# Attention stage of a four-layer kernel: the upper query tile's two key blocks share one 128x128 block per head in the softmax

**Profiler page.** The page is one execution under the profiler, slowest core; times in us unless marked ns, Lnnn a source line. Parts: engine busy times, 40 slices in busy tenths (PEclk is TensorE's granted clock), DMA queues, the critical chain, the costliest instruction groups (busy, mean ns, idle before and its releaser), DMA issues.

```text
span 1107.1 us, 18196 instructions
## 1 busy us (share of the span) xinstructions
PE 986.6 (89%) x5894; PEld 861.1 (78%) x5894; DVE 805.6 (73%) x1785; ACT 414.1 (37%) x1025; POOL 451.7 (41%) x633
## 2 busy tenths in 40 slices
PE   5899958999993889999998999999899999999876
PEld 4677736777773788888887888888788898888755
DVE  5767886656659867777775877777677777777676
ACT  5133354333324333333332333334233433333553
POOL 6965163111106643433433333433343343475452
PEclk9999969999996999999999999999999999999898
DMA  9410101111103001011011011011010010011002
GB/s 349 152 64 36 58 1 58 58 58 57 67 1 144 11 1 58 1 39 59 1 40 60 1 39 58 1 38 59 2 39 18 41 39 1 30 55 33 1 1 76
DMA packets 12046, 52.71 MB, mean 48 GB/s; under 512 B 1712, under 2 KB 2096, under 8 KB 8880
## 3 DMA queue, kind: packets, MB, share of 16 engines
q1 hardware_dynamic: 11952, 51.47, 13.0%
HBM read 49.37 MB, written 2.10 MB: 46 GB/s over the span
## 4 chain that ended last, share of the span: by engine, by line
PE 67%; DVE 18%; issue 8%; POOL 4%; ACT 2%; DMA 0%; DVEq 0%; ACTq 0%; SPq 0%; POOLq 0%
PE bank L1172 16%; PE bank L1174 16%; PE bank L1173 15%; PE bank L1277 5%; PE bank L1278 5%; DVE q_by_sin L1026 3%; PE bank L1440 2%; PE bank L1400 2%; PE bank L1283 2%; PE bank L1284 2%; DVE pT_lo L1030 2%; DVE q_by_cos L1021 2%; DVE stats L796 2%; DVE stats L811 1%; DVE xn_lo L832 1%
## 5 line engine op out<-in xcount | busy, mean ns | idle before, releaser
L598 POOL TENSOR_SCALAR probs<-probs,row_inv 128x128 f32<-128x128 f32 (+1 forms) x256 | 104.9, 433 | 140.0 <-DVE row_inv L1145 140.0
L557 POOL TENSOR_TENSOR qT<-q_by_cos,q_by_sin 128x512 f32<-128x512 f32 x64 | 82.5, 1290 | 194.8 <-DVE q_by_sin L1026 194.8
L736 ACT ACTIVATE probs<-probs,neg_max 128x128 f32<-128x128 f32 (+1 forms) x256 | 113.6, 445 | 97.5 <-DVE neg_max L1055 97.5
L1021 DVE TENSOR_TENSOR q_by_cos<-bank,cos_sin_T 128x512 f32<-128x512 f32 x64 | 44.2, 691 | 108.7 <-PE bank L1174 107.2
L1400 PE MATMUL bank<-ident,probs 128*128 128x128 f32 x384 | 60.8, 284 | 34.8 <-DVE pT_lo L1030 27.1
L1026 DVE TENSOR_TENSOR q_by_sin<-bank,cos_sin_T 64x512 f32<-64x512 f32 x128 | 88.2, 689 | 4.0
L722 ACT ACTIVATE pT_hi<-bank 128x512 fp32r<-128x512 f32 x96 | 57.2, 597 | 71.2 <-PE bank L1400 71.2
L1172 PE MATMUL bank<-xn_hi,qkv_odd_hi 128*128 128x256 f32 x256 | 74.7, 292 | 5.9 <-issue 5.9
L1047 DVE CUSTOM_DVE_ANT_0 probs<-bank,masks 128x128 f32<-128x128 f32 (+1 forms) x256 | 78.0, 351 | 1.5 <-PE bank L1440 0.5
L728 ACT ACTIVATE oT_hi<-bank 128x512 fp32r<-128x512 f32 x64 | 37.6, 588 | 109.7 <-PE bank L1174 109.6
L1400 PEld LDWEIGHTS bank<-ident,probs 128*128 128x128 f32 x384 | 44.4, 144 | 43.0 <-DVE pT_lo L1030 34.6
(11 more groups left out here) (182 smaller groups left out, 3308.5 us busy)
## 6 DMA issues: line engine op xcount, KB each, us to landing
f_raw<-f_w SPq DMA_DIRECT2D x14, 768.0 KB, 4.4
wo_raw<-a_wo SPq DMA_DIRECT2D x8, 1024.0 KB, 4.8
qkv_even_raw<-l_qkv SPq DMA_DIRECT2D x4, 1536.0 KB, 7.5
qkv_odd_raw<-l_qkv SPq DMA_DIRECT2D x4, 1536.0 KB, 6.7
lwo_even_raw<-l_wo SPq DMA_DIRECT2D x4, 1024.0 KB, 4.8
lwo_odd_raw<-l_wo SPq DMA_DIRECT2D x4, 1024.0 KB, 4.8
a_raw<-a_w SPq DMA_DIRECT2D x8, 320.0 KB, 3.1
x<-x_in SPq DMA_DIRECT2D x8, 256.0 KB, 4.5
```

The lines of the kernel that those rows point to most:

```text
L557: nc.gpsimd.tensor_tensor(qT[:, b % 2, :, 2 * j:2 * j + 2, :].rearrange("p t h c -> p h t c"), q_by_cos[:].rearrange("p (h t c) -> p h t c ...
L598: nc.gpsimd.tensor_scalar(probs[:, c], probs[:, c], row_inv[:, j:j + 1], 1.0, ALU.mult, ALU.mult).then_inc(probs_set, 1)
L736: nc.scalar.activation(probs[:, c], probs[:, c], ACT.Exp, bias=neg_max[:, j:j + 1], scale=SCALE, accum_out=row_sum[:, j:j + 1]).then_inc(e ...
L1021: nc.vector.tensor_tensor(by_cos, q, cos_sin_T[:, 0, None, :].to_broadcast([P, G // 2, 2 * P]), ALU.mult).then_inc(q_cos, 1)
```

**Timings so far.**

- median of three runs: 1109.57 us
- the profiled execution, its span: 1107.1 us
- TensorE matmul busy over the span: 986.6 us, 89%
- VectorE: 805.6 us, 73%
- ScalarE: 414.1 us, 37%
- GpSimd: 451.7 us, 41%
- chain of waits, by engine: TensorE 67%, VectorE 18%, issue 8%, GpSimd 4%, ScalarE 2%
- 900 to 950 us, in the attention stage: TensorE 48.24, VectorE 37.77, ScalarE 20.13, GpSimd 18.11 us of 50, granted clock 1.00

**Task.**

```python
q = (x @ wq).reshape(B, S, N_Q_HEADS, HEAD_DIM)      # S = 256, 32 heads of 128
k = (x @ wk).reshape(B, S, N_KV_HEADS, HEAD_DIM)     # 8 key heads, G = 4
v = (x @ wv).reshape(B, S, N_KV_HEADS, HEAD_DIM)
q, k = _rope(q, pos), _rope(k, pos)
scores = jnp.einsum('bqhgd,bshd->bhgqs', qg, k) * sm_scale
allowed = (j <= i) & (j > i - SLIDING_WINDOW)        # SLIDING_WINDOW = 128
scores = jnp.where(allowed[None, None, None], scores, neg)
attn = jax.nn.softmax(scores, axis=-1)
out = jnp.einsum('bhgqs,bshd->bqhgd', attn, v).reshape(B, S, N_Q_HEADS * HEAD_DIM)
return out @ wo
```

**Modification.** For the upper tile, VectorE copies the lower key block's scores over the upper block's masked columns (`copy_predicated`), and takes the maximum over that one block; the lower tile is masked and reduced for four heads at a time. ScalarE's exponentials read the upper tile's scores from PSUM and are 128 wide for all eight. The factor of the softmax moves into the rotation's table. GpSimd scales the probabilities in two instructions of 128x512 instead of eight. TensorE does two groups of four transposes instead of three. The turned block of the upper tile, high and low half, is then parted on GpSimd by four affine selects into the lower and upper key blocks, each with zeros where the other counts, and the product of the upper tile with V waits for these.

```diff
         bq = sb(ctx, "bq", [P, KV])
         fsc = sb(ctx, "fsc", [P, 2, FT])
         cos_sin = sb(ctx, "cos_sin", [P, 2, 2, D // 2])
-        masks = sb(ctx, "masks", [P, 2 * P])
+        later = sb(ctx, "later", [P, P])
         stats = sb(ctx, "stats", [P, TILES, 6])
...
                 u = 4 * g + b
+                w = u - 2
                 last_group = isinstance(g, int) and g == KV - 1
                 start = isinstance(u, int) and u == 0
+
+                def part_probs():
+
+                    for pT, block, sign, op in ((pT_hi, 2, -1, ALU.is_ge), (pT_lo, 2, -1, ALU.is_ge),
+                                                (pT_hi, 1, 1, ALU.is_gt), (pT_lo, 1, 1, ALU.is_gt)):
+                        if block == 2:
+                            wait_apart(pool, pT_hi_set if pT is pT_hi else pT_lo_set, 2 * w + 2)
+                        nc.gpsimd.affine_select(pT[:, block, :].rearrange("p (h c) -> p h c", h=G),
+                                                pT[:, 1, :].bitcast(F32).rearrange("p (h c) -> p h c", h=G),
+                                                pattern=[[0, G], [-sign, P]], compare_op=op, fill=0.0, base=0,
+                                                channel_multiplier=sign).then_inc(p_parted, 1)
 
                 def split_weights():
                     if first and b < 2:
...
                                             ALU.add).then_inc(k_rotated_set, 1)
                     rotate_q(1)
+                if third:
+                    part_probs()
                 if first and not start:
                     split_weights()
                 if last_group:
...
                 if second:
                     wait_apart(pool, row_inv_set, u)
-                    for j in range(2 * G):
-                        c = slice(j * P, (j + 1) * P) if j < G else slice((2 * j - G) * P, (2 * j - G + 2) * P)
-                        nc.gpsimd.tensor_scalar(probs[:, c], probs[:, c], row_inv[:, j:j + 1], 1.0,
-                                                ALU.mult, ALU.mult).then_inc(probs_set, 1)
+                    for t in range(2):
+                        c = slice(t * G * P, (t + 1) * G * P)
+                        p_tile = probs[:, c].rearrange("p (h c) -> p h c", h=G)
+                        inv = row_inv[:, t * G:(t + 1) * G, None].to_broadcast([P, G, P])
+                        nc.gpsimd.tensor_tensor(p_tile, p_tile, inv, ALU.mult).then_inc(probs_set, 1)
                 if norming:
...
 
                 def pT(j):
-                    act.wait_ge(pT_done, 3 * w + j + 1)
+                    act.wait_ge(pT_done, 2 * w + j + 1)
                     if not (isinstance(w, int) and w == 0):
                         act.wait_ge(pv_done, 2 * w)
-                    nc.scalar.activation(pT_hi[:, j, :], bank[2 + (j + 1) % 2][:, :], ACT.Copy).then_inc(pT_hi_set, 1)
+                    nc.scalar.activation(pT_hi[:, j, :], bank[3 - j][:, :], ACT.Copy).then_inc(pT_hi_set, 1)
 
                 def oT(t):
...
 
                 def exps(t):
-                    act.wait_ge(neg_max_set, 2 * v + t + 1)
                     for j in range(t * G, (t + 1) * G):
-                        c = slice(j * P, (j + 1) * P) if j < G else slice((2 * j - G) * P, (2 * j - G + 2) * P)
+                        c = slice(j * P, (j + 1) * P)
+                        if j % G == 0:
+                            act.wait_ge(neg_max_set, 3 * v + 1 + t)
+                        if j == G + 2:
+                            act.wait_ge(neg_max_set, 3 * v + 3)
                         if j == 0 and third:
                             act.wait_ge(row_inv_set, v)
-                        nc.scalar.activation(probs[:, c], probs[:, c], ACT.Exp, bias=neg_max[:, j:j + 1],
-                                             scale=SCALE, accum_out=row_sum[:, j:j + 1]).then_inc(exp_set, 1)
+                        if j == G and third:
+                            act.wait_ge(pT_done, 2 * w + 2)
+                        if t:
+                            i = j - G
+                            sbank = bank[4 + (3 * (b - 1) + 1 + i // 2) % 2]
+                            scored = sbank[:, (2 * (i % 2) + 1) * P:(2 * (i % 2) + 2) * P]
+                        else:
+                            scored = probs[:, c]
+                        nc.scalar.activation(probs[:, c], scored, ACT.Exp, bias=neg_max[:, j:j + 1],
+                                             scale=1.0, accum_out=row_sum[:, j:j + 1]).then_inc(exp_set, 1)
 
                 if second:
...
                     if isinstance(u, int) and u == 0:
                         norm_step(2, STEPS - 1)
                 if third:
-                    pT(2)
                     oT(0)
                 if second:
...
                         nc.vector.tensor_tensor(by_sin[to], q[source], tab, ALU.mult).then_inc(done, 1)
 
                 def pT(j):
-                    dve.wait_ge(pT_hi_set, 3 * w + j + 1)
-                    nc.vector.tensor_tensor(pT_lo[:, j, :], bank[2 + (j + 1) % 2][:, :],
-                                            pT_hi[:, j, :].bitcast(F32), ALU.subtract).then_inc(pT_lo_set, 1)
+                    dve.wait_ge(pT_hi_set, 2 * w + j + 1)
+                    nc.vector.tensor_tensor(pT_lo[:, j, :], bank[3 - j][:, :], pT_hi[:, j, :].bitcast(F32),
+                                            ALU.subtract).then_inc(pT_lo_set, 1)
 
                 def oT(t):
...
 
-                def mask_max(j):
-
-                    sbank = 4 + (3 * (b - 1) + (0 if j < G else 1 + (j - G) // 2)) % 2
-                    wait_apart(dve, score_done, 3 * v + (1 if j < G else 2 + (j - G) // 2))
-                    if j < G:
-                        c, sc, m = slice(j * P, (j + 1) * P), slice(j * P, (j + 1) * P), masks[:, P:2 * P]
-                    else:
-                        c = slice((2 * j - G) * P, (2 * j - G + 2) * P)
-                        sc, m = slice((j % 2) * 2 * P, (j % 2 + 1) * 2 * P), masks[:, :]
-                    nc.vector.tensor_tensor_reduce(out=probs[:, c], in0=bank[sbank][:, sc], in1=m, scale=1.0,
-                                                   scalar=LOWEST, op0=ALU.add, op1=ALU.max,
-                                                   accum_out=row_max[:, j:j + 1]).then_inc(masked_set, 1)
-
-                def negate(t):
-                    dve.wait_ge(masked_set, 8 * v + G * (t + 1))
+                def masked_max():
+
+                    wait_apart(dve, score_done, 3 * v + 1)
+                    p_tile = probs[:, 0:G * P].rearrange("p (h c) -> p h c", h=G)
+                    nc.vector.tensor_tensor(p_tile, bank[4 + 3 * (b - 1) % 2][:, :].rearrange("p (h c) -> p h c", h=G),
+                                            later[:, None, :].to_broadcast([P, G, P]), ALU.add).then_inc(masked_set, 1)
                     if third:
                         dve.wait_ge(exp_set, 8 * v)
-                    nc.vector.tensor_scalar(neg_max[:, t * G:(t + 1) * G], row_max[:, t * G:(t + 1) * G],
-                                            -SCALE, None, ALU.mult).then_inc(neg_max_set, 1)
+                    dve.wait_ge(masked_set, v + 1)
+                    nc.vector.tensor_reduce(neg_max[:, 0:G], p_tile, AXIS.X, ALU.max, negate=True)\
+                        .then_inc(neg_max_set, 1)
+
+                def selected_max(j):
+
+                    wait_apart(dve, score_done, 3 * v + 1 + j)
+                    s_pair = bank[4 + (3 * (b - 1) + j) % 2][:, :].rearrange("p (h t c) -> p h t c", h=2, t=2)
+                    nc.vector.copy_predicated(s_pair[:, :, 1, :],
+                                              later[:, None, :].bitcast(I32).to_broadcast([P, 2, P]),
+                                              s_pair[:, :, 0, :]).then_inc(selected_set, 1)
+                    dve.wait_ge(selected_set, 2 * v + j)
+                    nc.vector.tensor_reduce(neg_max[:, G + 2 * j - 2:G + 2 * j], s_pair[:, :, 1, :], AXIS.X, ALU.max,
+                                            negate=True).then_inc(neg_max_set, 1)
 
                 def add(t):
...
                     nc.vector.tensor_tensor(v_lo[:, b, :, :], kv[:, :, 1, :], v_hi[:, b, :, :].bitcast(F32),
                                             ALU.subtract).then_inc(v_lo_set, 1)
-                if third:
-                    pT(2)
                 if first:
                     if start:
...
                     products(1)
                 if second:
                     if third:
-                        dve.wait_ge(pT_done, 3 * w + 3)
-                    for j in range(G):
-                        mask_max(j)
-                    negate(0)
+                        dve.wait_ge(pT_done, 2 * w + 1)
+                    masked_max()
                 if third:
                     oT(0)
                 if second:
-                    for j in (4, 5):
-                        mask_max(j)
+                    selected_max(1)
                 if third:
                     oT(1)
                 if second:
```

(53 more changed lines are left out.)

**Predicted.** The prediction took TensorE to bound the attention stage. A net stall loss of 70 to 140 us, after the saving, plus 45 to 75 us for the clock was taken as 135 us together, giving 1245 us, range 1175 to 1325.

**After the run.** New time over old: 1.1026, so slower.

The changed kernel takes 1223.16 us (median of four runs, 1221.81 to 1225.69), the kernel before 1109.25 us beside it: a ratio of 1.1026, with a 95% interval of 1.1009 to 1.1043. It is slower by 114 us. The profiled execution's span is 1221.2 us, against 1107.1 us before.

A forecast was written before the change was run, and what follows sets the result against it.

The forecast's parts named there:

- The saving on TensorE: TensorE, each of 32 slots: the wait for pT_lo and third transpose group go, near 1.5 us each, 48 us in all.
- the other side: Strongest contrary case: TensorE's spare time or far cheaper selects swallow the stall, leaving 1062 us; faster by over 0.2%: 0.07.
- The place alone: Upper tile's product with V on TensorE: selects stand behind q's second rotation, so it waits 1.3 us even with free selects.
- The selects: Four affine selects on GpSimd: 0.62 to 1.2 us each, 2.5 to 4.8 for four; stall 3.8 to 6.1 in 30 slots.
- The clock behind each stall: TensorE's granted clock falls after each stall, slowing the output projection: 1.5 to 2.5 us more per slot, 45 to 75 us.
- VectorE and ScalarE lose work but are no limit: Attention stage: both engines lose some work, but neither is the limit; no size given.
- The choice of 135 us out of the sum: Net stall 70 to 140 us plus clock 45 to 75 us, taken as 135 together, since the clock may not fall each time.

**Why the prediction was right.**

The main cause of the 114 us is the place of the four selects in GpSimd's list. They stand behind the second rotation of q, which waits for a projection that TensorE has just ended, and TensorE needs their result 2.3 us after that projection. With the same selects moved ahead of the rotation, and nothing else changed, the kernel took 1054.61 us instead of 1223.16: the place costs 169 us, the wait itself and the half clock behind it. Without it the change is a gain of 5% over the kernel before (ratio 0.9506).

The prediction said 1245 us, range 1175 to 1325, slower with 0.91. Its steps:

- **The saving on TensorE, 1.5 us in each of the 32 slots (one key head and one sequence each), 48 us: right.** From the second group of transposes to the next projection the changed kernel takes 0.35 us, the kernel before 1.91, so 1.56 us less. With the selects moved, the whole change gained 53 us, and 49.6 of them lie between the first turning of k and the last (613.6 us instead of 663.2). The price that the prediction named for the other side, 1062 us, was 7 us off from that kernel's 1054.61. More than half of the saving is a wait and not work: in the kernel before, TensorE waited 27.1 us for pT_lo ahead of its transposes, 0.87 us at a time.

```profile
L1400 PE MATMUL bank<-ident,probs 128*128 128x128 f32 x384 | 60.8, 284 | 34.8 <-DVE pT_lo L1030 27.1
```

- **The place alone, a wait of 1.3 us for the product with V even if the selects were free: right.** With one select of 0.30 us at the same place the kernel took 1097.31 us and the stall was 1.51 us, so 1.2 us belong to the place; that kernel took 43 us more than the one with all selects moved.
- **The selects, estimated from a copy of the same tile (0.62 us) at 0.62 to 1.2 us each: only the low end holds.** One takes 0.638 us and they follow each other at 0.59, so four take 2.4 us. The stall was 3.62 us; 3.8 to 6.1 was expected, so it came out just below the range of this term. This is the term that was mis-sized: a select of one input costs what a copy of one input costs, and the upper bound, near the time of an addition with two inputs (1.29 us), had no row of a select behind it.
- **The clock behind each stall, 1.5 to 2.5 us per slot: right.** With the stall filled by matmuls of no use the clock stayed at full speed, and the kernel took 1161.37 us, a ratio of 1.0482 to the kernel before instead of 1.1026: 60 us less, 2.0 us per slot, with more work and the same wait. In the changed kernel the clock was at half for 3.4 us in 16 of the 30 slots and for 6.8 us in the other 14.
- **VectorE and ScalarE lose work but are no limit: right.** VectorE's busy time fell from 805.6 to 785.8 us and ScalarE's from 414.1 to 383.7, while the kernel got slower; with the selects moved, TensorE was busy for 576.64 of 580 us of the stage. They cannot be priced apart from these runs.
- **The choice of 135 us out of the sum: right by luck.** The steps add up to 70 to 140 us net of the saving and 45 to 75 us for the clock, 115 to 215 us together. The middle is 165 us, so 135 lies 30 below it and not "a little", and at the middle the forecast would have been 1275 us. The reason given was that the clock may not fall each time. It fell at or just behind the stall in all 30 slots. What made the low choice fit was the selects, which cost what a copy costs; the measured 114 us is at the low end of the sum.

The sum with the measured terms is 3.62 for the stall and 2.0 for the clock, less 1.6 saved: 4.0 us in each of 30 slots, 121 us. The traces agree. The time from the first turning of k to the last one is 663.2 us before and 783.4 us after, 120.2 us more; the weight loads of these transposes, first start and last start, before and then after:

```profile
L1384 PEld LDWEIGHTS bank<-ident,k_rotated x64: 138/139/182, 371.2 to 1034.4; 128*128 128x128 f32 x64
L1406 PEld LDWEIGHTS bank<-ident,k_rotated x64: 137/139/143, 371.7 to 1155.1; 128*128 128x128 f32 x64
```

Outside of it the changed kernel is about 6 us shorter. Part of that may be a wait of 3.89 us for the scaled probabilities at the end of the stage, which only the kernel before has and behind which its clock is at half; no run tests this.

The Trainium skill's page GPSIMD Engine Reference (section Engine selection) says that GpSimd is about half as fast as VectorE when an operation has two inputs and roughly at line rate with one. The traces agree: on 128x512 tiles the rotation's addition takes 1.28 us on GpSimd, where VectorE takes 0.69 for an operation of two inputs (q_by_cos, one of them in PSUM), and a select, with one input, takes 0.638 us, where VectorE's reduction of one such tile takes 0.69.

**What to carry to other kernels.**

When work is moved to an engine with idle time, ask at which point of its list it lands and what the instruction ahead of it waits for. GpSimd was idle for 2.6 us just before the rotation, with the selects' input ready, and none of that could be used, because an engine takes its list in order. Here, swapping two entries of the list was worth 169 us of 1223. And a stall on TensorE is to be priced with the low clock behind it: here 3.6 us of waiting in a slot cost 5.6, while 1.5 us of it cost no clock.

**What the runs showed of the hardware.**

- The clock's price depends on the length of the stall. With 3.62 us of idle time on TensorE in a slot the granted clock fell to half in all 30 slots, for 3.4 us in 16 of them and 6.8 us in 14; with 1.51 us in a slot it did not fall (1.00 over 620 us). A shorter gap can be enough when another lies just ahead of it: in the kernel before, TensorE was idle for 0.88 us, ran three matmuls and was idle for 2.39 us, and the clock was at half (0.50) from 779 to 782 us.
- Matmuls whose results are thrown away, 14 in each slot, kept it at full speed through a wait of 3.8 us and made the kernel 60 us faster (a ratio of 1.0482 to the kernel before instead of 1.1026).
- Where the granted clock falls, TensorE's busy time misleads: it was 986.6 us before and 1028.5 after with 128 instructions fewer, and 967.7 with the same instructions and the selects moved.
- GpSimd's scaling of a 128x512 tile by one factor for each row and head took 1.042 us as an operation with two inputs, one of them broadcast: less than the 1.28 us of the addition with two full inputs, more than the 0.64 us of a select.
